# Projecting and rotating block 0's keys and half of its queries inside the first feed-forward's last block

### What does this kernel compute?

```
x = x + 0.5 * ffn(layernorm(x))          # 16 experts, top 4 of a softmax, INNER 256, exact gelu
x = x + attention(layernorm(x))          # 2048 tokens, DIM 128, 16 heads of 8
x = x + 0.5 * ffn(layernorm(x))
# attention, on the normalised x:
Q = rope(x @ wq.T); K = rope(x @ wk.T); V = x @ wv.T
weights = softmax(Q @ K.T / sqrt(8))
out = (weights @ V) @ wo.T + wo_b
```

### What was edited?

An early start of the attention's prologue.

GpSimd normalises blocks 0 to 2 during the last units of the first feed-forward's last block. Their inverse deviations are computed by VectorE without a square root, in 15 small steps that stand between units 10 and 19 of that block; before, ScalarE's square root was followed by VectorE's normalisation of block 0 after the loop, and blocks 1 and 2 were normalised in the attention. TensorE transposes block 0 after unit 24 and projects both halves of its keys after units 29 and 30, transposes block 1 and projects one half of block 0's queries after the loop, and transposes block 2 behind the transposes of the last accumulator. ScalarE copies the transposed blocks, loads the square root's table with an unread activation and rounds the rotated keys to their high part. VectorE multiplies by the rotation's tables and adds. The tables (rope) and the planes of ones are loaded during units 11 to 25 and no longer at the block's end. The attention then starts with the storing of block 0's keys, with the low part, and with the second half of the queries. For this the first feed-forward's PSUM tile mid and the attention's st and acc become one shared tile, and acc_s is handed to the feed-forward; these renamings are left out below.

```diff
@@ -216,7 +216,15 @@
         UNREAD = 8
         TRANSPOSE_AT, SPREAD_COPY = (1, 4, 7), (2, 5, 8)
         AT_END = 3
-        EARLY, EARLY_TILES = 1, slice(0, (NB - 1) * TPB)
+        ROPE_AFTER, PLANES_AFTER = (5, 6, 7, 8), (9, 10, 11, 12)
+        EARLY, EARLY_TILES = NB - 1, slice(0, (NB - 1) * TPB)
+        RSQRT_AT = (10, 10, 11, 11, 12, 12, 13, 13, 14, 14, 15, 16, 17, 18, 19)
+        TRANSPOSE_EARLY, COPY_EARLY, PROJECT_EARLY = 24, 25, 29
+        if first:
+            h_early = [early_rows(stage, b) for b in range(EARLY)]
+            products, k_hi = rope_slot(stage, NB), rotated_high(stage)
+            rope = rope_slot(stage, 0)
+            s_pj, s_rot = sem("projected"), sem("rotated")
...
-            def load_late():
-                k_scratch, q_scratch = scratch
-                for b in range(NB):
-                    sp.dma_start(rope_slot(stage, b), dram["rope"][:, :, b * BLK:(b + 1) * BLK]).then_inc(s_late, 16)
-                for n, planes in enumerate((k_scratch, q_scratch)):
-                    for b in range(NB):
-                        sp.dma_start(planes[b, :, PLANES - 1, :], dram["plane"][n]).then_inc(s_late, 16)
-                sp.wait_ge(s_late, 16 * 3 * NB)
+            def load_rope(b, done):
+                sp.dma_start(rope_slot(stage, b), dram["rope"][:, :, b * BLK:(b + 1) * BLK]).then_inc(done, 16)
+
+            def write_planes(b):
+                for n, planes in enumerate(scratch):
+                    sp.dma_start(planes[b, :, PLANES - 1, :], dram["plane"][n]).then_inc(s_late, 16)
 
             def step(b, u):
                 e = u // HALVES
-                if first and isinstance(b, int) and (b, u) == (NB - 1, UNITS - 1):
-                    load_late()
+                if first and isinstance(b, int) and b == NB - 1 and u % HALVES == 1:
+                    if u // HALVES in ROPE_AFTER:
+                        n = ROPE_AFTER.index(u // HALVES)
+                        load_rope(n, s_late if n else s_ahead)
+                    if u // HALVES in PLANES_AFTER:
+                        write_planes(PLANES_AFTER.index(u // HALVES))
...
             blocks_loop(sp, step)
+            if first:
+                sp.wait_ge(s_late, 16 * (3 * NB - 1))
...
@@ -314,6 +326,13 @@
                 for c, m in AFTER_ROUTING:
                     split_low(c, m)
                 store_weights()
+                pool.wait_ge(s_mv, NB)
+                for b in range(EARLY):
+                    for t in range(TPB):
+                        T = b * TPB + t
+                        last = nc.gpsimd.tensor_scalar(h_early[b][:, t, :], x_tok[:, T, :], mv[:, T, 0:1], rstd[:, T:T + 1],
+                                                       ALU.subtract, ALU.mult)
+                    last.then_inc(s_h, 1)
...
@@ -417,9 +436,15 @@
                         copy_c2T(SPREAD_COPY.index(u) + 1)
                     if u - 1 in SPREAD_COPY:
                         copy_cT(SPREAD_COPY.index(u - 1) + 1)
+                elif first and isinstance(b, int) and (b, u) == (NB - 1, COPY_EARLY):
+                    copy_early(0)
                 elif u == 1:
                     act.wait_ge(s_c_stored, 16 * (NB - 1))
                     copy_acc(b - 1)
+
+            def copy_early(b):
+                act.wait_ge(s_tp, NB + b + 1)
+                nc.scalar.copy(hT[:, b * BLK:(b + 1) * BLK], (cb[:, 0, :], cb[:, 1, :], cb[:, 0, :])[b]).then_inc(s_hT, 1)
...
@@ -432,13 +457,13 @@
             copy_cT(0)
             blocks_loop(act, step)
             if first:
-                act.wait_ge(s_var, 2)
-                deviation(nc, ln, EARLY_TILES, s_sqrt)
+                copy_early(1)
+                nc.scalar.activation(warm[:], ident[:, 0:1], ACT.Sqrt)
             copy_acc(NB - 1)
             if first:
-                for b in range(EARLY):
-                    act.wait_ge(s_tp, NB + b + 1)
-                    nc.scalar.copy(hT[:, b * BLK:(b + 1) * BLK], cb[:, b, :]).then_inc(s_hT, 1)
+                act.wait_ge(s_rot, 1)
+                nc.scalar.copy(k_hi, rotated[:])
+                copy_early(2)
 
         @block.vector
         def _(dve):
...
@@ -580,11 +605,41 @@
                                         ALU.subtract).then_inc(s_glo, 1)
                 if finishing:
                     finish(b - 1, FINISH.index(u))
...
-                if first and isinstance(b, int) and (b, u) == (NB - 1, 12):
+                if first and isinstance(b, int) and b == NB - 1:
+                    for n, at in enumerate(RSQRT_AT):
+                        if at == u:
+                            rsqrt_step(n)
+
+            FINISH = (5, 6, 7, 9)
+
+            def rsqrt_step(n):
+
+                I32 = mybir.dt.int32
+                var, guess, square = (ln[:, i, EARLY_TILES] for i in range(3))
+                if n == 0:
                     dve.wait_ge(s_mv, NB - 1)
-                    variance(nc, mv, ln, EARLY_TILES, s_var)
-
-            FINISH = (5, 6, 7, 9)
+                    ins = nc.vector.tensor_scalar(var, mv[:, EARLY_TILES, 1], EPS, None, ALU.add)
+                elif n == 1:
+                    ins = nc.vector.tensor_scalar(square.bitcast(I32), var.bitcast(I32), 1, None, ALU.logical_shift_right)
+                elif n == 2:
+                    ins = nc.vector.tensor_scalar(guess.bitcast(I32), square.bitcast(I32), -1.0, float(0x5f3759df),
+                                                  ALU.mult, ALU.add)
+                elif n % 4 == 3:
+                    ins = nc.vector.tensor_tensor(square, guess, guess, ALU.mult)
+                elif n % 4 == 0:
+                    ins = nc.vector.tensor_tensor(square, square, var, ALU.mult)
+                elif n % 4 == 1:
+                    ins = nc.vector.tensor_scalar(square, square, -0.5, 1.5, ALU.mult, ALU.add)
+                elif n < 2 + 4 * NEWTON:
+                    ins = nc.vector.tensor_tensor(guess, square, guess, ALU.mult)
+                else:
+                    nc.vector.tensor_tensor(rstd[:, EARLY_TILES], square, guess, ALU.mult).then_inc(s_mv, 1)
+                    return
+                ch.link(ins)
+
+            def multiply_early(m):
...
@@ -612,10 +667,10 @@
                 weigh(1)
             blocks_loop(dve, step)
             if first:
-                dve.wait_ge(s_sqrt, 2)
-                inverse_deviation(nc, ch, ln, rstd, EARLY_TILES)
-                for b in range(EARLY):
-                    normalize_block(nc, x_tok, mv, rstd, h_tok, b, s_h)
+                dve.wait_ge(s_ahead, 16 * 3)
+                multiply_early(0)
+                multiply_early(1)
+                nc.vector.tensor_tensor(rotated[:], products[:, 0, :], products[:, 1, :], ALU.add).then_inc(s_rot, 1)
             for part in range(len(FINISH)):
...
@@ -781,6 +836,27 @@
                 mm.then_inc(s_down, 1)
                 if u == 3 and not (isinstance(b, int) and b == 0):
                     transpose_y(b - 1)
+                if first and isinstance(b, int) and b == NB - 1:
+                    if u == TRANSPOSE_EARLY:
+                        transpose_early(0)
+                    if u in (PROJECT_EARLY, PROJECT_EARLY + 1):
+                        project_early(u - PROJECT_EARLY)
+
+            def transpose_early(b):
+                pe.wait_ge(s_h, NB + b + 1)
+                if b == 2:
+                    pe.wait_ge(s_hT, 1)
+                for t in range(TPB):
+                    mm = nc.tensor.transpose((cb[:, 0, :], cb[:, 1, :], cb[:, 0, :])[b][:, t * P:(t + 1) * P],
+                                             h_early[b][:, t, :], ident[:])
+                mm.then_inc(s_tp, 1)
+
+            def project_early(n):
+                pe.wait_ge(s_gelu, NB * UNITS + n + 1)
+                if n == 0:
...
@@ -791,14 +867,12 @@
 
             blocks_loop(pe, step)
             if first:
-                keep_busy(mid[:, 0, :], AT_END)
+                transpose_early(1)
+                project_early(2)
             transpose_y(NB - 1)
             if first:
-                keep_busy(mid[:, 0, :], AT_END)
-                for b in range(EARLY):
-                    pe.wait_ge(s_h, NB + b + 1)
-                    transpose_block(nc, cb[:, b, :], h_tok, b, ident, s_tp)
-                keep_busy(mid[:, 0, :], AT_END)
+                transpose_early(2)
+                keep_busy(mid[:, 3, :], AT_END)
 
...
@@ -1077,15 +1162,14 @@
                                acc[:].rearrange("p (n d) -> p n d", d=DK)).then_inc(s_ve, 1)
 
             def high(n):
-                act.wait_ge(s_rot, n + 1)
+                act.wait_ge(s_rot, n)
                 if n >= 2:
...
@@ -1101,15 +1185,12 @@
 
             act.wait_ge(s_var, 1)
             deviation(nc, ln, LAST_TILES, s_sqrt)
-            high(0)
-            copy_h(0)
             high(1)
             copy_values(0)
-            copy_h(1)
             high(2)
             copy_values(1)
             copy_raw(0)
-            copy_h(2)
+            copy_h()
```

(91 more changed lines are left out.)

4 lines of the change are left out of this document (2 added, 2 removed).

### What did one profiled run look like?

The page is one execution under the profiler, slowest core; times in us unless marked ns, Lnnn a source line. Parts: engine busy times, 40 slices in busy tenths (PEclk is TensorE's granted clock), DMA queues, the critical chain, the costliest instruction groups (busy, mean ns, idle before and its releaser), DMA issues. The chain is left out here.

```text
span 1109.5 us, 23021 instructions
## 1 busy us (share of the span) xinstructions
PE 1077.3 (97%) x8306; PEld 594.9 (54%) x8306; DVE 999.4 (90%) x1376; ACT 924.1 (83%) x1642; POOL 63.9 (6%) x91
## 2 busy tenths in 40 slices
PE   8899999999999999999999999999999989999998
PEld 4677777754443434333433443344344447787876
DVE  6699998989899999999999999999996378898987
ACT  5788888842599999999999999999999768888886
POOL 5200000025200000000000000000000000000000
PEclk9999999999999999999999999999999999999999
DMA  8132222457100000000000000000000002332231
GB/s 216 35 94 89 92 90 89 123 214 247 66 11 2 11 11 11 2 11 11 5 8 11 11 2 11 11 12 1 1 1 2 1 1 70 93 100 95 94 100 52
DMA packets 38046, 58.51 MB, mean 53 GB/s; under 512 B 3808, under 2 KB 13152, under 8 KB 37920
## 3 DMA queue, kind: packets, MB, share of 16 engines
q1 hardware_dynamic: 36848, 55.85, 16.7%
q0 software_dynamic: 432, 0.98, 0.3%
q10 hardware_dynamic: 672, 0.42, 0.1%
HBM read 49.64 MB, written 9.70 MB: 53 GB/s over the span
## 5 line engine op out<-in xcount | busy, mean ns | idle before, releaser
L1161 DVE TENSOR_REDUCE at_mpart<-at_ring_ps 128x2 f32<-128x1024 f32 x512 | 584.1, 1217 | 11.9 <-PE at_ring_ps L1305 10.5
L1145 ACT ACTIVATE stage<-at_st_ps 128x512 f32<-128x512 f32 x980 | 522.6, 597 | 37.1 <-PE at_st_ps L1337 19.0
L1347 PE MATMUL at_acc_ps<-stage,at_v 128*9 128x256 f32 x4096 | 316.7, 381 | 8.1 <-ACT at_acc_s L1072 7.9
L1337 PE MATMUL at_st_ps<-qm,kr 32*128 32x512 f32 x1002 | 313.6, 494 | 0.0
L1337 PEld LDWEIGHTS at_st_ps<-qm,kr 32*128 32x128 f32 x1002 | 152.6, 181 | 207.6 <-ACT stage L1145 141.5
L1305 PE MATMUL at_ring_ps<-kr,qm 32*128 32x512 f32 x1024 | 255.5, 495 | 1.6 <-DVE at_mpart L1161 1.6
L399 ACT ACTIVATE f_g<-f_mid_ps,b 128x512 f32<-128x512 f32 x256 | 176.6, 690 | 54.7 <-PE f_mid_ps L713 54.5
L568 DVE TENSOR_TENSOR f_gc<-f_g,f_c_all 128x512 f32<-128x512 f32 x236 | 163.2, 692 | 32.1 <-ACT f_g L399 17.5
L579 DVE TENSOR_TENSOR f_gl<-f_gc,f_gh 128x512 fp32r<-128x512 f32 x256 | 176.6, 690 | 0.3
L414 ACT CAST f_gh<-f_gc 128x512 fp32r<-128x512 f32 x256 | 156.4, 611 | 2.2 <-DVE f_gc L568 2.2
L1347 PEld LDWEIGHTS at_acc_ps<-stage,at_v 128*9 128x9 f32 x4096 | 61.3, 88 | 134.0 <-issue 72.2
(11 more groups left out here) (201 smaller groups left out, 625.5 us busy)
## 6 DMA issues: line engine op xcount, KB each, us to landing
f_c_all<-c_scratch SPq DMA_DIRECT2D x118, 256.0 KB, 3.2
stage<-in_w SPq DMA_DIRECT2D x8, 512.0 KB, 8.2
kr<-k_scratch SPq DMA_DIRECT2D x16, 256.0 KB, 4.4
qm<-q_scratch SPq DMA_DIRECT2D x16, 256.0 KB, 2.6
stage<-in_rope SPq DMA_DIRECT2D x4, 512.0 KB, 7.7
k_scratch<-stage SPq DMA_DIRECT2D x6, 256.0 KB, 2.8
q_scratch<-at_by_gpsimd_hi SPq DMA_DIRECT2D x6, 256.0 KB, 2.5
x_tok<-in_x SPq DMA_DIRECT2D x4, 256.0 KB, 6.2
```

The source lines that it names most:

```text
L1145: nc.scalar.activation(probs[:, 2 * (T % DEEP) + head // 2, head % 2 * BLK:(head % 2 + 1) * BLK], st_ps[:, n % SCORES, :], ACT.Exp, scale= ...
L1161: nc.vector.tensor_reduce(part[:, 2 * pair:2 * pair + 2, t, c], ring[:, bank], AX_X, ALU.max).then_inc(s_red, 1)
L1337: nc.tensor.matmul(bank, kr[rows, g, s * P:(s + 1) * P], qm[g][rows, :], start=True, stop=True).then_inc(s_st, 1)
L1347: mm = nc.tensor.matmul(acc[QUAD * h:QUAD * h + VW, at:at + HALF], v[:, s, g * HG + h, :], probs[:, 2 * ((G * STEPS + s) % DEEP) + h // 2, ...
```

### How fast was the old version?

| what | value |
|---|---|
| median of three runs | 1111.16 us (1110.81 to 1111.39) |
| the profiled execution's own time | 1111.28 us |
| span of the profile | 1109.5 us |
| TensorE busy | 1077.3 us, 97% |
| VectorE busy | 999.4 us, 90% |
| ScalarE busy | 924.1 us, 83% |
| GpSimd busy | 63.9 us, 6% |
| granted TensorE clock | 0.997 of full speed |

### Faster or slower?

The edit hardly moved the run time (+0.26%).

| | kernel before | changed kernel | ratio, 95% interval |
|---|---|---|---|
| median, first session (8 runs each) | 1111.15 us | 1114.70 us | 1.0026 [1.0017, 1.0035] |
| median, second session (19 and 10 runs) | 1111.38 us | 1114.77 us | 1.0028 [1.0018, 1.0037] |
| span of the first profiles | 1109.5 us | 1113.5 us | |

What follows compares the result with a forecast made beforehand. A chain through the saturated last feed-forward block, the tail and the attention's prologue was taken to set the span; 3.3 us gained against about 3.2 us of costs gave near zero, 1110.9 us, range 1108.0 to 1113.0.

Steps and rivals of the forecast that it cites:

- the prologue: Attention's start up to the first maxima: maxima start about 11.5 us after the attention's start instead of 14.8, 3.3 us gained.
- the last block: First feed-forward's last block, TensorE saturated: small steps cost some 0.7 us, block 0's transposes 0.4 us.
- the tail: Stretch finishing block 3: last accumulator's copy about 2.6 us later, of which the addition to the tokens loses 2.1 us.
- the rule that whatever moves the first maxima moves the end by as much: Attention: VectorE's reductions run without gaps after the first maxima, so moving these moves the end.
- The small steps of the inverse deviation: VectorE, last block: 15 steps of about 0.2 us; ten in units 10 to 14 exceed spare time, some 0.7 us reaches TensorE.
- The transposes: Last feed-forward block: block 0's transposes add 0.4 us.
- The strongest way to the other side: Tail: the table load runs ahead of the copies while ScalarE waits, almost nothing is lost, time about 1108.3 us.

### Why was the prediction wrong?

The forecast was a sum near zero, 1110.9 us in a range up to 1113.0: the prologue would win 3.3 us, the last block would lose 1.1 us and the tail 2.1 us. The kernel took 1114.7 us, against 1111.15 us before. Two steps failed: the cost of the last block, forecast at 1.1 us and measured at 2.97 us, and the rule that whatever moves the first maxima moves the end by as much.

**The main cause of the outcome.** Of the 3.4 us by which the changed kernel is slower, 1.2 us lie in the stages that the change touches, and 2.2 us in the position of VectorE's later code. With three unread instructions put at the start of VectorE's program, and the small tile that they write, the excess over the kernel before fell from 3.39 us (1114.77 against 1111.38, ratio 1.0028 [1.0018, 1.0037]) to 1.18 us (1112.72 against 1111.54, ratio 1.0012 [1.0001, 1.0023]), and what was left is about what the touched stages cost (1.15 to 1.39 us in the profiles). By an estimate from the two intervals the 2.2 us are known to about 1.6 us either way. Eight of the ten runs with the three instructions took 1112.95 us or less, and the fastest of eighteen runs of the changed kernel 1113.45 us. Without those 2.2 us the time lies inside the forecast range, as the 1112.72 us show, with the last block's cost missed all the same.

**The 2.2 us: a place that the prediction did not look at.** It took the time beyond the first maxima as unchanged. From the first maxima's end to the second feed-forward's first accumulator the kernel before took 683.09 us, the changed one 684.82 and 685.49 us in its two profiles, and the one with three more instructions 682.72 us. In all four profiles with the changed kernel's VectorE program, two of them with one thing moved on another engine, VectorE stood idle for 0.23 to 0.24 us, with nothing shown that it waited for, just before the second gate product of the second feed-forward; in the five with a program of another length ahead of that product it did not. The first down projection came 0.3 us later by it, and TensorE stood idle for longer ahead of it. These are its rows in the kernel before, in the changed kernel, and in the changed kernel with the table load put ahead of the copy of block 1:

```profile
919.43 0.49 PE L779 MATMUL f_acc_ps<-f_gh,w2h 128*128 128x512 f32 x1 [1.75 <-DVE f_gl L579]
921.86 0.51 PE L834 MATMUL f_acc_ps<-f_gh,w2h 128*128 128x512 f32 x1 [2.06 <-DVE f_gl L604]
918.73 0.50 PE L834 MATMUL f_acc_ps<-f_gh,w2h 128*128 128x512 f32 x1 [1.92 <-DVE f_gl L604]
```

In three of those four profiles, with 2.03 to 2.06 us of idle time there, TensorE's granted clock then fell to the lower of its two levels, 0.5 of full speed (1.2 of 2.4 GHz). In the fourth, the last of these rows with 1.92 us, it did not, and neither did it in the five without the pause, with 1.73 to 1.75 us. The windows of the changed kernel (bounds in us, length, busy time and count of PE, PEld, DVE, ACT and POOL, then the granted clock, the DMA share and GB/s):

```profile
918.00:922.00 4.00, 1.94 (x8) 1.28 (x9) 3.35 (x10) 3.09 (x6) 0.00 (x0) 1.00 0.05 12
922.00:926.00 4.00, 4.00 (x14) 3.23 (x15) 2.21 (x4) 1.84 (x4) 0.00 (x0) 0.62 0.16 52
...
924.00:926.00 2.00, 2.00 (x8) 1.68 (x7) 0.21 (x1) 0.78 (x2) 0.00 (x0) 0.50 0.31 104
```

and those of the kernel with three more instructions:

```profile
918.00:922.00 4.00, 2.27 (x10) 1.56 (x9) 3.92 (x9) 3.11 (x6) 0.00 (x0) 1.00 0.05 12
922.00:926.00 4.00, 4.00 (x21) 3.26 (x20) 2.23 (x5) 3.00 (x6) 0.47 (x1) 1.00 0.19 66
```

In the same 4 us, TensorE without a gap in both, 14 matmuls were done at a granted clock of 0.62 and 21 at 1.00. That the pause hangs on the code's position is shown by the three instructions; that the clock fell because of the longer idle time is not shown, it is what the nine profiles fit. An earlier stretch at the lower clock, ending 5 to 6 us ahead of that down projection, stands in five of the nine profiles, the kernel before's among them, and is not the cause: with it alone the stage took 682.89 to 683.10 us, with no low stretch 682.72 to 682.97 us. The Trainium skill (TensorE: Matmul & The Clock Gate, section "What's actually happening") has the two levels, set by how busy the engine has lately been, and says that the same kernel can meet the change at another place in each run; the traces agree, as the changed kernel shows both stretches in its first profile and only the later one in its second. As for the pause, the Trainium skill (Runtime: NRT & Kernel Launch, section "Instruction fetch mechanics") says that an engine's instructions are refilled in blocks of 256 and that crossing into the next block is mostly hidden. No run here shows the fetch itself, so what makes the pause of 0.24 us stays open.

**The last block: forecast 1.1 us lost, measured 2.97 us.** The small steps of the inverse deviation came out near their forecast, in part by luck: with seven in place of fifteen, never two in one unit, the block took 0.85 us less, against 0.7 us forecast for the excess, while the forecast's own terms, ten steps of 0.2 us less five units' spare 0.14 us, give 1.3 us. The transposes were taken as TensorE's time alone, 0.4 us. What failed is the order on ScalarE: its copy of the transposed block stood after its work for unit 25, ahead of the next gelu, while TensorE reaches the transposes only behind unit 24's down projection. ScalarE waited 1.34 us there, and with the copy one unit later the block took 0.80 us less. The other failure is the two projections of keys near the end, which the prediction left out of the sum. They are float32, and each is recorded with about 1 us on TensorE, ahead of a down projection:

```profile
228.04 1.02 PE L858 MATMUL shared_ps<-hT,wqk 128*128 128x512 f32 x2
228.61 0.68 PE L834 MATMUL f_acc_ps<-f_gh,w2h 128*128 128x512 f32 x1
```

From the first of the three down projections of unit 29 to the last one of the block the kernel before took 2.74 us and the changed one 3.69 us, 0.95 us more; part of the projections' time fell where TensorE had waited for VectorE before (0.43 us ahead of one of these down projections). With all three moved (seven steps, the copy a unit later, the projections after the loop, in a kernel that also had the table load ahead of the copy of block 1) the block took 44.46 us against 44.02 us before, and the 0.44 us left is about what the transposes were expected to cost. That kernel took 1110.06 us, 1.32 us less than the kernel before, with two of the three Newton steps left out; its tail stayed at 3.99 us, as VectorE now waited 2.44 us there for the projections.

**The tail: forecast 2.1 us lost, measured 1.85 us.** The mechanism was right: the table load of 1.28 us stood between the copy of block 1 and the copy of the last accumulator, and with the load ahead of the first copy the tail took 2.69 us and not 4.18. The strongest way to the other side, that the load runs ahead while ScalarE waits, did not come about by itself, as ScalarE kept the written order; written that way it came about, with 0.36 us of the tail's loss left. Its price of 1108.3 us was too low by its own terms: the forecast of 1110.9 us less the tail's 2.1 us gives 1108.8 us. The one run of the kernel with the load ahead took 1110.54 us.

**The prologue: forecast 3.3 us won, measured 3.44 us.** This step held: 11.36 us against 14.80 us, and 11.1 to 11.7 us in the seven profiles that start the attention in the changed way. The queries' low part left 4.70 us after the attention's start (242.34 less 237.64; forecast near 4.8), and the first maxima 6.66 us later, as before.

So the work was really moved, and the attention's prologue really shrank; the time was given back in the last block and the tail, 4.82 us in the first profile, and then once more in the second feed-forward. What stays open is the reason of the pause, how often the clock falls behind it (each run's granted clock is known only as a mean over the whole run, 0.994 to 0.998 in the changed kernel's eighteen, which does not tell where it fell), and the 0.9 us by which the program's start differs between profiles.

### What carries over to other kernels?

Work moved into a saturated loop is priced unit by unit on each engine's own order: a copy that waits for another engine holds up all that its engine has to do behind it, and one unit later the same copy met no wait (0.80 us less here), and a table load put ahead of a wait instead of behind it saved 1.49 us. A change in the number of instructions moves all later code of that engine; where the excess sits in untouched code, compare the untouched stage's idle time row by row, look for "issue", and shift the program by a few unread instructions before a reason is sought in the work itself.

### What did the runs show of the hardware?

- Three unread VectorE instructions, of 128x1 each, were worth 2.2 us of 1114 us (known to about 1.6 us either way), through a pause of 0.24 us and, in most profiles that had it, a stretch of the lower clock.
- A stretch of the lower clock behind the second feed-forward's first down projection went with 684.7 to 685.5 us up to its first accumulator, against 682.7 to 683.1 us without it; a stretch of like length some 10 us earlier went with no more than 683.1 us.
- GpSimd took 1462 ns on average for one normalisation of a 128x128 tile, where VectorE took 1.11 us for four of them in the kernel before; the twelve lasted from 212.58 to 230.00 us of the span. TensorE had no wait on them in this profile, block 2's transposes starting at 234.90 us.
- The unread square root started 0.02 us after its table load had ended (232.38 and 1.28, then 233.68).
